# Attention rows split before a DMA transpose, and a rotated step, in a gated cross-attention layer

**Profiler page.** How to read it: one execution, slowest core, us unless ns; L and a number is a source line. 1 busy time by engine, 2 the same in 40 slices (tenths; PEclk the granted TensorE clock), 3 DMA queues, 4 the chain that set the end, 5 groups by cost and what they waited for, 6 DMA issues and landing times.

```text
span 646.3 us, 12391 instructions
## 1 busy us (share of the span) xinstructions
PE 586.2 (91%) x4727; PEld 293.9 (45%) x4756; DVE 484.7 (75%) x1026; ACT 397.5 (62%) x614; POOL 416.7 (64%) x343
## 2 busy tenths in 40 slices
PE   2769899999999999999999999999999999998494
PEld 1333545444454545444454545444454545454341
DVE  5997678878687878778687878778687866757464
ACT  3846775666858475666858475666858474553640
POOL 4644749395776849396676849496675848182663
PEclk9889999999999999999999999999999999999798
DMA  8958132917355362916355362917356252313104
GB/s 303 289 131 228 42 61 58 245 33 229 66 200 87 121 157 58 245 35 227 66 198 89 126 154 53 249 33 229 65 199 89 87 127 66 108 33 131 26 8 162
DMA packets 128314, 82.60 MB, mean 128 GB/s; under 512 B 119040, under 2 KB 119552, under 8 KB 122368
## 3 DMA queue, kind: packets, MB, share of 16 engines
q1 hardware_dynamic: 128256, 81.81, 47.8%
HBM read 38.80 MB, written 16.78 MB: 86 GB/s over the span
## 4 chain that ended last, share of the span: by engine, by line
PE 30%; DVE 27%; ACT 25%; issue 10%; POOL 5%; DMA 2%; SPq 1%; DVEq 0%; ACTq 0%; POOLq 0%
PE ps_proj L330 21%; ACT p L634 9%; ACT pT_hi L636 7%; DVE res L861 5%; ACT qT_hi L618 4%; DVE res L830 4%; DVE nmax L823 3%; PE ps_tr L422 3%; DVE pT_lo L806 3%; POOL res L1103 3%; PE ps_score L363 2%; ACT ps_tr L652 2%; DVE qT_lo L818 2%; DVE attT_lo L877 2%; ACT y L641 2%
## 5 line engine op out<-in xcount | busy, mean ns | idle before, releaser
L330 PE MATMUL ps_proj<-xnT,wq_hi 128*128 128x512 f16 x512 | 154.9, 385 | 3.3 <-DMA xnT<-xn_hilo 3.3
L1092 POOL TENSOR_TENSOR pT_lo<-p,pT_hi 128x1024 f16<-128x1024 f32 x48 | 101.6, 2129 | 51.3 <-ACT pT_hi L636 51.3
L599 ACT ACTIVATE attT_hi<-ps_tr 128x512 f16<-128x512 f32 x64 | 38.1, 598 | 131.5 <-PE ps_tr L422 131.5
L1081 POOL TENSOR_TENSOR xn_hilo<-xn,xn_hilo 128x512 f16<-128x512 f32 x64 | 76.0, 1197 | 49.5 <-ACT xn_hilo L599 49.5
L330 PE MATMUL ps_proj<-wo_hi,attT_hi 128*128 128x512 f16 x256 | 97.5, 381 | 5.0 <-DVE attT_lo L877 5.0
L330 PE MATMUL ps_proj<-xnT,wq_lo 128*128 128x512 f16 x256 | 98.0, 383 | 0.0
L330 PE MATMUL ps_proj<-wo_lo,attT_hi 128*128 128x512 f16 x256 | 97.0, 379 | 0.0
L330 PE MATMUL ps_proj<-wo_hi,attT_lo 128*128 128x512 f16 x256 | 97.0, 379 | 0.0
L818 DVE SCALAR_TENSOR_TENSOR qT_lo<-ps_proj,bqk,qT_hi 128x512 f16<-128x512 f32 x64 | 47.9, 749 | 54.0 <-ACT qT_hi L618 54.0
L1103 POOL TENSOR_TENSOR res<-res,bias_b 128x512 f32<-128x512 f32 x64 | 79.3, 1272 | 10.8 <-DVE pT_lo L806 10.8
L1077 POOL TENSOR_TENSOR rstd<-ve,half 128x2 f32<-128x2 f32 x32 | 22.5, 702 | 91.2 <-DVE ve L841 91.2
(11 more groups left out here) (105 smaller groups left out, 1182.2 us busy)
## 6 DMA issues: line engine op xcount, KB each, us to landing
res<-in_x SPq DMA_DIRECT2D x16, 1024.0 KB, 5.8
x_in<-in_x SPq DMA_DIRECT2D x15, 1024.0 KB, 7.0
out_x<-res SPq DMA_DIRECT2D x15, 1024.0 KB, 4.8
x_in<-in_x SPq DMA_DIRECT2D x2, 512.0 KB, 4.7
y<-in_L_xattn_Wq SPq DMA_DIRECT2D x1, 1024.0 KB, 8.2
pT_hi<-in_L_ffn_ternary_weight SPq DMA_DIRECT2D x1, 1024.0 KB, 5.9
att<-in_L_xattn_Wo SPq DMA_DIRECT2D x1, 1024.0 KB, 7.8
out_x<-res SPq DMA_DIRECT2D x2, 512.0 KB, 3.3
```

The costliest lines, as they stand in the source:

```text
L330: last = pe.matmul(dst, lhsT, rhs, start=k0 and n == 0, stop=k1 and n == len(pairs) - 1)
L1081: gp.tensor_tensor(xn_hilo[:, t, 1, :], xn[:, t % 2, :], xn_hilo[:, t, 0, :], ALU.subtract).then_inc(xn_split, 1)
L1092: gp.tensor_tensor(pT_lo[:, 2 * c:2 * c + 2, :].rearrange("p a n -> p (a n)"), p32[:, c % 2, :], pT_hi[:, 2 * c:2 * c + 2, :].rearrange("p ...
```

**Timings so far.**

| | us |
|---|---|
| time, median of 3 runs (lowest to highest) | 649.42 (648.77 to 649.73) |
| the profiled execution: its own time / its span | 648.07 / 646.3 |
| TensorE busy (share of the span) | 586.2 (91%) |
| VectorE busy | 484.7 (75%) |
| ScalarE busy | 397.5 (62%) |
| GpSimd busy | 416.7 (64%) |
| DMA queue, share of 16 engines' span | 47.8% |
| mean granted TensorE clock | 0.983 of full speed |

**Task.**

```python
def attention(q, k, v):                      # 16 heads of 32
    qh, kh, vh = heads(q @ Wq + bq), heads(k @ Wk + bk), heads(v @ Wv + bv)
    attn = softmax(einsum('bhqd,bhkd->bhqk', qh, kh) / sqrt(32))
    return concat(einsum('bhqk,bhkd->bhqd', attn, vh)) @ Wo + bo

def ffn(x):                                  # ternary weight, 8-bit activations
    x_int = clip(round(x / scale), -127, 127)
    return einsum('bsi,oi->bso', x_int * scale, ternary_weight - 1) + bias

x = x + tanh(g_xattn) * attention(layernorm(x), ctx, ctx)
x = x + tanh(g_ffn) * ffn(layernorm(x))
```

**Change tried.** In all groups but the last two (G0 and G1), the attention rows are split into high and low halves as rows (`high_att` on ScalarE, `low_att` on VectorE, into `att_hilo`) and both halves are transposed by two DMA transposes per group into `attT`. G0 and G1 keep the transposes on TensorE. The step is rotated: it begins with the values (`apply_v`) and the division of group s-1, and the second half of the feed-forward of group s-2, and the order on every engine is new. Feed-forward results of tiles 0 and 1 go to the banks of `ps_tr`, where the second norm is written as well. The bias additions on GpSimd are spread over the step. The ending works G1 in three parts (tiles 0 and 1, tile 2, tile 3) and has a new order.

```diff
+LAST_PARTS = ((0, 2), (2, 3), (3, 4))
-        attT_hi = sb("attT_hi", [P, C, GT], F16)
-        attT_lo = sb("attT_lo", [P, C, GT], F16)
+        att_hilo = sb("att_hilo", [P, T, 2, D], F16)
+        attT = sb("attT", [P, T, 2, C, P], F16)
...
+            def transpose_att(s):                          # SyncE
+                for n in range(2):
+                    sp.wait_ge(att_split, T * s + 2 * n + 2)
+                    tiles = slice(2 * n, 2 * n + 2)
+                    sp.dma_start(attT[:, tiles, :, :, :].rearrange("p t h c n -> p (t h c) n"),
+                                 att_hilo[:, tiles, :, :].rearrange("p t h d -> p (t h d)"),
+                                 transpose=True).then_inc(attT_landed[n], 16)
...
+                if has(s + 3): ... x_in load               # SyncE step, new order
+                if slot == 0: place_values(b, bank)
+                transpose_att(s - 1)
+                if has(s + 2): transpose_xn(s + 2, slot)
+                if has(s - 2): store(s - 2, slot)
+                load_res(s, b, slot)
+                for n in range(2): transpose_yq(s - 1, n)
...
             def step(s, b, slot, bank):                    # TensorE
+                apply_v(s - 1, b_ahead, bank_ahead, 0)
+                apply_v(s - 1, b_ahead, bank_ahead, 1)
+                project_q(s + 1, s, 1 - slot, 0, first)
+                apply_v(s - 1, b_ahead, bank_ahead, 2)
+                apply_v(s - 1, b_ahead, bank_ahead, 3)
+                if has(s - 2):
+                    feed_forward(s - 2, s, 2)
+                    feed_forward(s - 2, s, 3)
+                score_for_max(s, b, slot, 0)
+                project_q(s + 1, s, 1 - slot, 0, second)
+                score_for_max(s, b, slot, 1)
+                project_q(s + 1, s, 1 - slot, 1)
+                score_for_max(s, b, slot, 2)
+                project_out(s - 1, s, 0, first)
+                score_for_max(s, b, slot, 3)
+                project_out(s - 1, s, 0, second)
+                project_out(s - 1, s, 1)
+                transpose_max(s)
+                project_out(s - 1, s, 2, first)
+                score(s, b, slot, 0)
+                score(s, b, slot, 1)
+                project_out(s - 1, s, 2, second)
+                score(s, b, slot, 2)
+                score(s, b, slot, 3)
+                project_out(s - 1, s, 3)
+                project_q(s + 1, s, 1 - slot, 2)
+                project_q(s + 1, s, 1 - slot, 3)
+                feed_forward(s - 1, s, 0)
+                feed_forward(s - 1, s, 1)
...
+                high_att(s - 1, 0)                         # ScalarE step
+                high_att(s - 1, 1)
+                next_xn(0)
+                next_xn(1)
+                high_att(s - 1, 2)
+                high_att(s - 1, 3)
+                high_qT(s + 1, 0)
+                next_xn(2)
+                next_xn(3)
+                high_qT(s + 1, 1)
                 max_rows(s)
+                deviation2(s - 1, 1 - slot, 0)
+                probabilities(s, 0)
+                deviation2(s - 1, 1 - slot, 1)
+                probabilities(s, 1)
+                scaled_norm2(s - 1, 1 - slot, 0)
+                scaled_norm2(s - 1, 1 - slot, 1)
+                deviation2(s - 1, 1 - slot, 2)
+                probabilities(s, 2)
+                deviation2(s - 1, 1 - slot, 3)
+                probabilities(s, 3)
+                scaled_norm2(s - 1, 1 - slot, 2)
+                scaled_norm2(s - 1, 1 - slot, 3)
                 high_qT(s + 1, 2)
                 high_qT(s + 1, 3)
...
+            def low_att(s, t):                             # VectorE
+                dve.wait_ge(att_hi_ready, T * s + t + 1)
+                V.tensor_tensor(att_hilo[:, t, 1, :], att[:, t, :], att_hilo[:, t, 0, :],
+                                ALU.subtract).then_inc(att_split, 1)
```

More of the change, by code:

```diff
@@ L160, in build @@
         bv_hi, bv_lo = (p32[:, 1, i:i + 256].bitcast(F16).rearrange("p (k n) -> p k n", k=C) for i in (0, 256))
-        ctxT_hi = attT_hi[:, 0:CI, :]
-        ctxT_lo = attT_hi[:, CI:C, :]
-        wk_hi, wk_lo = attT_lo[:, 0:2, :], attT_lo[:, 2:4, :]
+        ctxT_hi, ctxT_lo, wk_hi, wk_lo = (attT[:, t, :, :, :].rearrange("p h c n -> p h (c n)") for t in range(T))
         wv_hi, wv_lo = yq[:, 0:2, :].bitcast(F16), yq[:, 2:4, :].bitcast(F16)
@@ L210, in build, with score_bank, y_bank, ffn_bank @@
         x1_biased, ffn_done, out_ready = sem("x1_biased"), sem("ffn_done"), sem("out_ready")
+        yqT_last = sem("yqT_last")
         block = ctx.enter_context(nc.Block())
+        def score_bank(t):
+            return ps_score[:, t // 2, t % 2 * 512:(t % 2 + 1) * 512]
+        def y_bank(g, t):
+            return score_bank(t) if g == G0 else ps_tr[:, 1 - t % 2, :]
+        def ffn_bank(g, t):
+            if g == G0:
+                return score_bank(t)
+            return ps_proj[:, t % 2, :] if (g == G1 and t < 2) or (g == G0 - 1 and t >= 2) else y_bank(g, t)
         def kv_bank(n):
@@ L304, in _ @@
             sp.wait_ge(kv_split, C + B // 2)
-            step(0, 0, 0, 0)
+            load_res(0, 0, 0)
+            transpose_xn(2, 0)
             run_steps(step)
-            sp.wait_ge(out_stored[1], 16 * (B1 + 1))
-            sp.dma_start(res[:, 1, :, :], x_g[G1]).then_inc(res_loaded[1], 16)
+            store(G0 - 1, 1)
+            load_res(G1, B1, 1)
             transpose_yq(G0, 0)
             transpose_yq(G0, 1)
-            for n in range(2):
-                sp.wait_ge(ffn_done, T * G0 + 2 * n + 2)
-                transpose_yq(G1, n)
+            for n, (first, last) in enumerate(LAST_PARTS):
+                sp.wait_ge(ffn_done, T * G0 + last)
+                sp.wait_ge(yq_ready, 2 * G1 + n + 1)
+                sp.dma_start(yqT[:, first:last, :, :].rearrange("p t c n -> p (t c) n"),
+                             yq[:, first:last, :].rearrange("p t d -> p (t d)"),
+                             transpose=True).then_inc((*yqT_ready, yqT_last)[n], 16)
             sp.wait_ge(out_ready, T * (G0 + 1))
             sp.dma_start(out_g[G0], res[:, 0, :, :]).then_inc(out_stored[0], 16)
[L317 to L320, removed]
+            for n, (first, last) in enumerate(LAST_PARTS):
+                sp.wait_ge(out_ready, T * G1 + last)
+                sp.dma_start(out_g[G1][:, first:last, :], res[:, 1, first:last, :]).then_inc(out_stored[1], 16)
             sp.wait_ge(out_stored[0], 16 * (G // 2 + 1))
-            sp.wait_ge(out_stored[1], 16 * (G // 2 + 2))
+            sp.wait_ge(out_stored[1], 16 * (G // 2 + 3))
         @block.tensor
@@ L333, in project_q @@
             def project_q(g, s, slot, c, ks=range(C)):
[L334 to L340, removed]
+                if ks[0] == 0 and c >= 2:
+                    if has(g - 2):
+                        pe.wait_ge(x1_ready, T * (g - 2) + c + 1)
+                    else:
+                        pe.wait_ge(qT_ready, C * g + c - 1)
+                elif ks[0] == 0 and has(g - 1):
                     pe.wait_ge(qT_ready, C * (g - 1) + c + 3)
@@ L423, in transpose_att, with project_out @@
                 last.then_inc(att_transposed, 1)
-            def project_out(g, s, t):
+            def project_out(g, s, t, ks=range(C)):
                 if t >= 2:
                     pe.wait_ge(x1_ready, T * g + t - 1)
-                pe.wait_ge(attT_ready, T * g + t + 1)
-                ts = slice(t * P, (t + 1) * P)
-                for k in range(C):
[L432 to L446, removed]
+                elif g == G0:
+                    pe.wait_ge(out_ready, T * (g - 1) + t + 3)
+                elif g < G0:
+                    pe.wait_ge(qT_ready, C * (g + 2) + t + 1)
@@ new lines, in project_out @@
+                if g >= G0:
+                    pe.wait_ge(attT_ready, T * (g - G0) + t + 1)
+                else:
+                    pe.wait_ge(attT_landed[t // 2], 16 * (g + 1))
+                for k in ks:
+                    last = split_mm(ps_proj[:, t % 2, :],
+                                    ((attT[:, t, 0, k, :], wo_hi[:, k, :]), (attT[:, t, 0, k, :], wo_lo[:, k, :]),
+                                     (attT[:, t, 1, k, :], wo_hi[:, k, :])), k == 0, k == C - 1)
+                if ks[-1] == C - 1:
+                    last.then_inc(wo_done, 1)
@@ new lines, in feed_forward @@
+            def feed_forward(g, s, t):
+                if g == G0 or g == G1 and t >= 2:
+                    pe.wait_ge(y_rounded, T * g + t + 1)
+                elif g == G1:
+                    pe.wait_ge(x1_ready, T * g + t + 3)
+                elif t < 2:
+                    pe.wait_ge(y_rounded, T * g + t + 3)
+                elif g == G0 - 1:
+                    pe.wait_ge(qT_ready, C * G1 + t + 1)
+                else:
+                    pe.wait_ge(out_ready, T * g + t - 1)
+                if g == G1 and t == T - 1:
+                    pe.wait_ge(yqT_last, 16)
+                else:
+                    pe.wait_ge(yqT_ready[t // 2], 16 * (g + 1))
```

(240 more changed lines are left out.)

151 lines of the change are left out of this document (84 added, 67 removed).

**Outcome.** The kernel now needs 8.7% more time.

The changed kernel takes 705.6 us (median of 4 runs, 704.23 to 706.37) against 649.33 us before: 1.0865 times as long, interval 1.0843 to 1.0887. It is 56 us slower, not 33 us faster.

What follows compares the result with a forecast made beforehand. TensorE was taken to bound the steady state, a step taking 36.37 us. From 649.4 us, 35 for removed TensorE work, plus 7 charged for ScalarE and rounding, minus 5 at the ending, gave 616 us, range 604 to 631.

Steps and rivals of the forecast that it cites:

- TensorE bounds the step, so what leaves TensorE leaves the time, 2.5 us in each of 14 steps.: Steady state: TensorE busy 37.72 of 39.00 us; fp32 transposes and waits removed, fourteen steps x 2.5 us = 35 us.
- 2.3 was read for the transposes: TensorE's fp32 transposes of all groups but the last two: 4 tiles x 0.58 = 2.3 us per step removed.
- the 0.4 us of waits: VectorE waits between transpose and projection, said to go with the transposes, about 0.4 us per step.
- at nearly the same work: ScalarE and VectorE split rows in place of transposed tiles, at nearly the same work (598 and 681 ns).
- 0.5 us charged per step for ScalarE and the rounding.: Probabilities, squares and norms closely follow transposed maxima on ScalarE; feed-forward waits for last rounding: 0.5 us per step, 7 us.
- The ending gives back 5 us.: Ending: moved work fills the 6.45 us wait before the last values, giving back about 5 us.
- The strongest way to end slower: Attention transposes queue behind other transfers, over 3 us late in 14 steps: 42 us cost, 652 us; any slowdown over 0.2%: 0.05.
- The rival that TensorE's order costs the time: Theory B, formed after the result: feed-forward ahead of next values awaits last rounding; moving it predicted 648 us; no chance given.

**Why the prediction was wrong.**

The main cause: in the new step VectorE's SBUF operations run while GpSimd works in SBUF, are held by it, and stand on the loop that sets the step. Two edits that keep all the work, the 128x2 scaling of reciprocal roots in two single columns and GpSimd's additions behind VectorE's splits and last subtraction, took the changed kernel from 705.6 to 653.65 us. That is 52 of the 56 us lost; the scaling alone gave 27.5 of them, to 678.1 us. About 12 of the 52 are TensorE's clock, which the waits had let fall in twelve of thirteen steps and in only one with both edits. The forecast of 616 us is another 38 us below 653.65, and that part stays open.

- *TensorE bounds the step, so what leaves TensorE leaves the time, 2.5 us in each of 14 steps.* This is the step that failed. TensorE did lose work, though the size was off as well: 33.57 us busy in a step at full clock against 35.09 before, 1.5 us where 2.3 was read for the transposes (the trace before holds 227 of the 256 feed-forward matmuls, so the true loss is a little more). With the 0.4 us of waits the prediction's own terms make 2.7 and not 2.5. But a loop through all engines sets the new step. The last rounding releases the feed-forward, then come values, division, split, row maxima and low half of the queries on VectorE, then the output projection, the second norm and again the rounding. TensorE idles 5.7 of 40.65 us, where it idled 1.3 of 36.37.
- *ScalarE and VectorE split rows "at nearly the same work".* True on ScalarE (626 against 598 ns), wrong on VectorE. Out of PSUM the split took 681 ns; from SBUF, with both inputs there, 1,091 ns on average, because GpSimd's additions and subtractions run beside it. Kept apart from them it took 742 ns.
- *Not seen at all: what GpSimd does beside VectorE in the new order.* The second 128x2 scaling of a step went to 2.09 us, beside GpSimd's own subtraction; the first took 0.23. Before, the two took 0.90 and 0.22 us, so one was held there too, but for some 0.7 us and not 1.9. The last probabilities' subtraction went from 1.23 to 1.90 us: the kernel before let GpSimd wait for it before its bias additions, and the change drops that wait and spreads the additions over the step. The wait was not put back alone. With it put back and the scaling in single columns the subtraction began earlier, beside GpSimd's own, and took 2.19 us.
- *0.5 us charged per step for ScalarE and the rounding.* Too little: TensorE waits about 3 us per step for the rounding (41.3 us in 14 times) and 1.3 us for the probabilities on ScalarE (18.6 us in 14 times). After the wait for the rounding its granted clock is at 0.50 in ten of thirteen steps, the lower of its two levels (1.2 GHz), and in one of them eight feed-forward matmuls took 3.40 us; with both edits the wait was 1.55 us, the clock stayed up and they took 1.90. The one step whose clock stayed at 1.00 took 39.6 us instead of 40.65, so the clock is about 1 us of the loss in a step.
- *The ending gives back 5 us.* The mechanism was right: the wait of 6.45 us before the last values went to 0.2 us. From group 13's first reciprocal root to the end it is 79.6 us against 88.1, but the start up to group 0's first root is 9.5 us longer, so the 8.5 us are not the ending's alone.
- *The strongest way to end slower: attention transposes late on the DMA queue.* Wrong cause. They landed within 6.1 us and TensorE did not wait for them. With the transposes put back on TensorE in the rotated step the kernel took 712.87 us.
- The rival that TensorE's order costs the time found no support: with the first two feed-forward tiles moved behind the next values it took 706.55 us, and the wait stood before the values instead.

Keeping GpSimd's additions apart from VectorE also moves them in GpSimd's list, and no run moved them without keeping them apart. That the shorter holding is what gave the time is read from the trace: four splits shortened from 1,178 to 742 ns are 1.7 us per step, and at full clock the step went from 38.4 to 37.1 us between the two runs.

What stays open is why the new step, with much of the held time gone, still takes 36.7 to 38.0 us beside 33.4 us of TensorE work. The traces show 1.3 us of waits for the probabilities on ScalarE, about 1.2 to 1.5 us for the rounding or for the last subtraction, which GpSimd's own subtraction still holds at 2.19 us, and some waits for the attention transposes (7.8 us in the whole run, none before), one of them 2.56 us long. Moving the feed-forward tiles in this kernel too gave 653.29 us, and the wait moved again. Which of the others would bring the step down wasn't tried.

**What to carry to other kernels.**

Before a step is re-ordered, list for each VectorE operation whether its inputs lie in SBUF and what GpSimd does at that moment: a split that moves from PSUM to SBUF, or GpSimd work that moves beside VectorE's chain, can cost more than the matmuls that it saves. An engine at 97% bounds a kernel only as long as the order keeps the other engines' chains shorter; sum the loop through all engines in the new order, not only the busiest engine. When moving a wait gains nothing, look at what is slow behind it.

**What was not expected of the hardware.**

- A VectorE scaling of 128x2 elements was held 2.09 us, to the end of a GpSimd operation, and two of 128x1 in its place took 0.33 us together beside the same operation. Beside a GpSimd reciprocal root of 128x4 the 128x2 scaling took 0.23 us. Writing it in single columns was worth 27.5 us in a kernel of 700.
- The holding goes both ways: GpSimd's bias addition took 1.72 instead of 1.27 us when VectorE's split had begun before it.
- The length of one wait did not decide TensorE's clock. A wait of 2.77 us was followed by eight matmuls at the lower clock in most steps and by eight at full clock (1.90 us) in three; with the scaling alone in single columns that wait was 1.55 us, and in six of thirteen steps the clock fell later, behind waits of 1.39 to 1.9 us.
